# Sorted rows without the residual; expert steps gather it by token; mixing opening and row copies rearranged

**Profiler page.** The page is one execution under the profiler, slowest core; times in us unless marked ns, Lnnn a source line. Parts: engine busy times, 40 slices in busy tenths (PEclk is TensorE's granted clock), DMA queues, the critical chain, the costliest instruction groups (busy, mean ns, idle before and its releaser), DMA issues. The chain is left out here.

```text
span 1236.7 us, 27459 instructions
## 1 busy us (share of the span) xinstructions
PE 1160.2 (94%) x8858; PEld 786.5 (64%) x8867; DVE 761.7 (62%) x2126; ACT 529.7 (43%) x1123; POOL 466.0 (38%) x678
## 2 busy tenths in 40 slices
PE   8999999999999999999898799999999999999996
PEld 3546465464554645546444456666666999999996
DVE  4555667856667577675546357666673655565654
ACT  5445454544544454544442345544433333333330
POOL 3334335244252441524421122443352444444444
PEclk9999999999999999999999989999999999999998
DMA  7233324043241432323212164544445111111210
GB/s 219 74 97 105 105 76 132 18 117 108 72 116 38 117 108 67 83 58 89 70 26 70 38 194 117 187 167 156 137 154 197 50 50 54 53 50 55 57 43 9
DMA packets 114285, 115.42 MB, mean 93 GB/s; under 512 B 29868, under 2 KB 100271, under 8 KB 114096
## 3 DMA queue, kind: packets, MB, share of 16 engines
q1 hardware_dynamic: 108816, 100.53, 28.3%
q0 software_dynamic: 4432, 12.66, 2.7%
q10 hardware_dynamic: 976, 1.45, 0.4%
HBM read 53.60 MB, written 23.30 MB: 62 GB/s over the span
## 5 line engine op out<-in xcount | busy, mean ns | idle before, releaser
L960 ACT ACTIVATE probs<-ps_b 128x512 f32<-128x512 f32 (+2 forms) x352 | 174.5, 537 | 91.6 <-PE ps_b L1422 36.5
L583 POOL TENSOR_SCALAR_AFFINE_SELECT probs<-probs 128x512 f32<-128x512 f32 x128 | 81.8, 639 | 266.3 <-ACT probs L960 262.9
L2827 PE MATMUL ps_c<-keep_w,e_hT 128*128 x624 | 141.0, 379 | 0.0
L2827 PEld LDWEIGHTS ps_c<-keep_w,e_hT 128*128 128x128 f32 x624 | 115.7, 190 | 14.1
L702 DVE CUSTOM_DVE_ANT_0 ps_a<-ps_a,mask_qk 128x256 f32<-128x256 f32 x224 | 89.0, 451 | 18.8 <-PE ps_a L1246 18.7
L696 DVE TENSOR_REDUCE top<-ps_a 128x2 f32<-128x512 f32 (+1 forms) x112 | 74.2, 684 | 28.7 <-PE ps_a L1246 27.8
L2788 ACT ACTIVATE e_yT<-ps_d 128x256 f32<-128x256 f32 x39 | 14.9, 384 | 172.6 <-PE ps_d L2806 172.6
L1246 PE MATMUL ps_a<-k_rows,q_rows 96*128 96x256 bf16 (+1 forms) x512 | 84.5, 260 | 4.6 <-DVE top L702 2.7
L1801 ACT ACTIVATE e_w_now<-keep_w 128x1024 f32 x78 | 78.1, 1049 | 22.8 <-issue 22.8
L1277 PE MATMUL ps_b<-q_rows,k_rows 98*128 98x256 bf16 (+1 forms) x512 | 75.3, 260 | 0.2
L2816 PE MATMUL ps_a<-e_yT,e_w_now 128*128 128x128 f32 x640 | 74.8, 275 | 0.3 <-ACT e_yT L2788 0.3
(11 more groups left out here) (247 smaller groups left out, 2420.0 us busy)
## 6 DMA issues: line engine op xcount, KB each, us to landing
q_rows<-parts SPq DMA_DIRECT2D x96, 128.0 KB, 2.4
k_rows<-parts SPq DMA_DIRECT2D x96, 128.0 KB, 2.4
q_rows<-q_parts SPq DMA_DIRECT2D x96, 128.0 KB, 2.4
e_row<-sorted_rows SPq DMA_DIRECT2D x38, 258.0 KB, 2.7
keep_w<-in_e_w SPq DMA_DIRECT2D x16, 512.0 KB
keep_w<-in_e_w SPq DMA_DIRECT2D x8, 1024.0 KB
x_in<-in_x SPq DMA_DIRECT2D x8, 512.0 KB, 4.3
x_res<-in_x SPq DMA_DIRECT2D x8, 512.0 KB, 4.9
```

Source lines behind the costliest of these rows:

```text
L583: nc.gpsimd.affine_select(own, own, [[0, TILES], [1, P]], ALU.is_ge, keep_zero, base=0, channel_multiplier=-1).then_inc(probs_cut.sem, 1)
L960: nc.scalar.activation(probs[:, user % 2, lo:lo + width], ps_exp[:, f % 2, 0:width], ACT.Exp).then_inc(exp_done.sem, 1)
L2827: mm = nc.tensor.matmul(ps_out[:, s, 0:D], hT[:, s, f, :], w2[:, bass.ds(e * KF * D + f * D, D)], start=(f == 0), stop=(f == KF - 1))
```

**Old kernel.**

| what | value |
|---|---|
| time, median of 3 runs | 1242.06 us (1239.85 to 1243.87) |
| the profiled execution: its own time, its span | 1238.38 us, 1236.7 us |
| TensorE busy (matmul) | 1160.2 us, 94% |
| VectorE / ScalarE / GpSimd busy | 761.7 / 529.7 / 466.0 us |
| mean granted TensorE clock | 0.992 |
| mixing program begins, expert program's first matmul on a row | 685.8 us, 943.6 us |
| SyncE's four issues of the last 16 rows x 4 tiles of `x_in` (L558) | 682.22 us, 2.46 us together |
| mixing, group 0: first score matmul to group 1's first | 700.44 to 727.85 us |
| mixing, group 2: the same | 754.96 to 782.07 us |
| granted clock from 690 to 710, 710 to 730, 730 to 750 us | 0.98, 0.83, 1.00 |
| GpSimd's scatter of a result (L2731), mean of one | 1,036 ns |

**Reference program.**

```python
x = x + windowed_attention(_layernorm(x))            # 16 heads, within a sequence
x = x + cross_attention(_layernorm(x), ctx)          # 64 context rows per sequence
x = x + ffn_block(_layernorm(x))

def ffn_block(x):                                     # x read as [S=8, B=512, 256]: mixing across the 8
    y = _layer_norm(x + _mha(x), g1, be1)             # sequences at one position, 4 heads of 64
    return _layer_norm(y + _moe(y), g2, be2)

def _moe(y):
    idx = jnp.argmax(y @ Wg.T, axis=-1)               # one of 8 experts for each token
    for e in range(E):                                # relu(y @ W1[e] + b1[e]) @ W2[e] + b2[e]
        out = out + (idx == e)[:, None] * ffn_e(y)
```

**Change tried.**

- A sorted row is 260 float32 instead of 516: y and the token. The mixing program loads no x2 into the rows, and its scatter doesn't wait for such a load. The fillers and the expert program's row loads are as short.
- In the expert program GpSimd gathers the x2 rows of step j + 1 by token with an indirect transfer in step j; the sum of x2 and be2 for step j, formerly made a step ahead, is made in step j once its gather has landed, ahead of the variance.
- The probabilities of the mixing program no longer share their buffer with the expert program's rows.
- At the mixing program's opening, the norm of group 1 is done before group 0's attention, not inside it, and GpSimd adds the output bias to group 0 before it takes group 1's variance.
- Of the last copies into `x_in`, two are issued by ScalarE and two by SyncE, instead of four by SyncE.
- 50 filler matmuls instead of 66 end the mixing program.

```diff
@@ attention program, sync (L557) and scalar (after L1179)
-                for c in range(TILES):
+                for c in range(KD):
                     sp.dma_start(x_in[(B - 1) * POS:B * POS, c, :],
                                  x1_of(B)[c * POS:(c + 1) * POS, 0, :]).then_inc(group_loaded.sem, 16)
...
+                act.wait_ge(ln_done.sem, ln_done.count(B, 0))
+                act.wait_ge(x2_ready.sem, x2_ready.count(B, 1))
+                for c in range(KD, TILES):
+                    act.dma_start(x_in[(B - 1) * POS:B * POS, c, :],
+                                  x1_of(B)[c * POS:(c + 1) * POS, 0, :]).then_inc(group_loaded.sem, 16)
@@ mixing program
-ROW = 2 * D + 4
+ROW = D + 4
...
-        probs = ahead.row[:, :, 0:MH * P]
+        probs = sb("m_probs", [P, TILES, MH * P])
...
-                    if n >= 2:
-                        sent = rows_sent[n % 2]
-                        sp.wait_ge(sent.sem, sent.count(n // 2, 0))
-                    load_rows(n)
...
                 def send_rows(n, tiles=range(TILES)):
-                    loaded = rows_loaded[(n - 1) % 2]
-                    wait_apart(pool, pool_passed, loaded.sem, loaded.count((n - 1) // 2, 16 * B))
...
                 ln_first(0)
                 pool.wait_ge(consts_set.sem, CONSTS_SET)
+                for h in range(2):
+                    bias(0, h)
                 ln_first(1)
-                iteration(0)
+                ln_first(2)
                 iteration(1)
@@ mixing program, vector
                     if route:
                         post_norm_statistics(n, whole)
-                    else:
-                        ln_statistics(1)
-                    if project:
+                    if project and route:
                         dve.wait_ge(xnb_ready.sem, xnb_ready.count(n, 2))
                         ln_apply(n + 1)
...
                 ln_statistics(0)
                 ln_apply(0)
+                ln_statistics(1)
+                dve.wait_ge(xT_ready.sem, xT_ready.next(-1, KD))
+                dve.wait_ge(xnb_ready.sem, xnb_ready.count(0, 2))
+                ln_apply(1)
                 iteration(0)
@@ mixing program, tensor
                 ranks(NGROUPS)
-                keep_warm(66)
+                keep_warm(50)
@@ expert program, sync: a row's buffer is free once yb is made (was xb)
-                        sp.wait_ge(xb_ready.sem, xb_ready.count(j - UNROLL, 1))
+                        sp.wait_ge(yb_ready.sem, yb_ready.count(j - UNROLL, 1))
@@ expert program, gpsimd
+                def gather(i, u):
+
+                    j, s = i * UNROLL + u, u % 2
+                    if not (isinstance(j, int) and j < 2):
+                        wait_apart(pool, pool_passed, xb_ready.sem, xb_ready.count(j - 1, 0))
+                    wait_apart(pool, pool_passed, token_ready.sem, token_ready.count(j, 1))
+                    nc.gpsimd.indirect_dma_start(
+                        out=x_now[:, s, :], out_offset=None, in_=t["x2"].rearrange("s n d -> (s n) d"),
+                        in_offset=bass.IndirectOffsetOnAxis(ap=token[:, u % UNROLL, :], axis=0), bounds_check=B * S - 1,
+                        oob_is_err=False).then_inc(gathered[s].sem, 16)
+
+                def expert_residual(i, u):
 
                     j = i * UNROLL + u
                     e = expert_of(pool, j)
                     await_row(pool, i, u)
                     nc.gpsimd.tensor_tensor(yb[:, u % 2, :], row[:, u % UNROLL, 0:D], b2[:, bass.ds(e * D, D)],
                                             ALU.add).then_inc(yb_ready.sem, 1)
-                    nc.gpsimd.tensor_tensor(xb[:, u % 2, :], row[:, u % UNROLL, D:2 * D], be2[:, :],
-                                            ALU.add).then_inc(xb_ready.sem, 1)
+
+                def block_residual(i, u):
+
+                    s = u % 2
+                    pool.wait_ge(gathered[s].sem, gathered[s].count(i * 2 + u // 2, 16))
+                    nc.gpsimd.tensor_tensor(xb[:, s, :], x_now[:, s, :], be2[:, :], ALU.add).then_inc(xb_ready.sem, 1)
 
                 def step(i, u):
                     j, s = i * UNROLL + u, u % 2
                     if is_step(i, u + 1):
-                        residuals(i, u + 1)
+                        gather(i, u + 1)
+                        expert_residual(i, u + 1)
+                    block_residual(i, u)
                     pool.wait_ge(moments_ready.sem, moments_ready.count(j, 1))
...
-                residuals(0, 0)
+                gather(0, 0)
+                pool.wait_ge(consts_loaded.sem, 48)
+                expert_residual(0, 0)
                 rounds(pool, step)
```

More of the change, by code:

```diff
@@ L1887, in mixing_program @@
         x_loaded = signal("m_x_loaded", 16 * B, -16 * B)
-        rows_loaded = [signal(f"m_rows_loaded{side}", 16 * B) for side in range(2)]
         ln_stats = signal("m_ln_stats", TILES)
@@ L2008, in load_x @@
                                      t["x2_groups"][m, s].rearrange("(c i) d -> i c d", i=POS)).then_inc(x_loaded.sem, 16)
[L2010 to L2013, removed]
                 def load_expert(e):
@@ L2056, in _ @@
                 nc.gpsimd.memset(ones16[:, :], 1.0).then_inc(consts_set.sem, 1)
-                nc.gpsimd.memset(rows[:, :, :, 2 * D:ROW], 0.0).then_inc(consts_set.sem, 1)
+                nc.gpsimd.memset(rows[:, :, :, D:ROW], 0.0).then_inc(consts_set.sem, 1)
                 nc.gpsimd.memset(filler[:, :], 0.0).then_inc(consts_set.sem, 1)
                 pool.wait_ge(consts_set.sem, CONSTS_SET - 2)
-                nc.gpsimd.memset(filler[:, 2 * D:2 * D + 1], NO_TOKEN).then_inc(consts_set.sem, 1)
+                nc.gpsimd.memset(filler[:, D:D + 1], NO_TOKEN).then_inc(consts_set.sem, 1)
                 nc.gpsimd.tensor_scalar(b_qs[:, :], b_q[:, :], M_SCALE, None, ALU.mult).then_inc(consts_set.sem, 1)
@@ L2082, in number_rows @@
                     wait_apart(pool, pool_passed, token_next.sem, token_next.count(n, 0))
-                    nc.gpsimd.tensor_copy(rows[:, (n - 1) % 2, :, 2 * D], token[:, :]).then_inc(token_written.sem, 1)
+                    nc.gpsimd.tensor_copy(rows[:, (n - 1) % 2, :, D], token[:, :]).then_inc(token_written.sem, 1)
                     wait_apart(pool, pool_passed, token_written.sem, token_written.count(n, 1))
@@ L2100, in iteration @@
                         for h in range(2):
-                            if n > 0:
-                                pool.wait_ge(mixed_ready.sem, mixed_ready.count(n, h + 1))
+                            pool.wait_ge(mixed_ready.sem, mixed_ready.count(n, h + 1))
                             bias(n, h)
[L2104 to L2107, removed]
+                    for k, own in enumerate(post_norm_parts(n)):
+                        post_norm_rstd(n, k, own)
+                    number_rows(n)
                     if more:
@@ L2625, in expert_program @@
         yb = sb("e_yb", [P, 2, D])
+        x_now = sb("e_x_now", [P, 2, D])
         xb = sb("e_xb", [P, 2, D])
@@ L2655, in expert_program @@
         stored = [signal(f"e_stored{u}", 16) for u in range(2)]
+        gathered = [signal(f"e_gathered{u}", 16) for u in range(2)]
         passed = signal("e_waits_passed_vector", 0)
@@ L2707, in _ @@
                 nc.gpsimd.memset(eps[:, :], EPS).then_inc(consts_set.sem, 1)
-                pool.wait_ge(consts_set.sem, 2)
-                pool.wait_ge(consts_loaded.sem, 48)
-                def residuals(i, u):
+                nc.gpsimd.memset(x_now[:, :, :], 0.0).then_inc(consts_set.sem, 1)
+                wait_apart(pool, pool_passed, consts_set.sem, 3)
+                def gather(i, u):
[8 more added lines that the diff above has]
+                def expert_residual(i, u):
                     j = i * UNROLL + u
@@ L2747, in hidden @@
                     await_row(dve, i, u)
-                    nc.vector.tensor_copy(token[:, u % UNROLL, :], row[:, u % UNROLL, 2 * D:2 * D + 1]).then_inc(token_ready.sem, 1)
+                    nc.vector.tensor_copy(token[:, u % UNROLL, :], row[:, u % UNROLL, D:D + 1]).then_inc(token_ready.sem, 1)
                     for f in range(KF):
```

**Forecast.** TensorE, busy 94% of the span, was taken to bound the kernel, with gains only where it waits. -3.4 - 1 - 0.7 - 2.5 + 0.6 = -7 us gave 1235 us, between 1229.5 and 1241; faster by over 0.3% with 0.78.

**Effect.** Change in run time: -0.38%.

The changed kernel takes 1237.6 us (median; 1234.64 to 1240.48) against 1242.24 us for the kernel before, timed beside it (1239.2 to 1244.91). The ratio is 0.9962 with a 95% interval of 0.9954 to 0.997: 4.6 us faster, 0.4%. The profiled execution of the changed kernel took 1236.71 us, with a span of 1235.0 us. That is only 1.7 us less than the span before: the profiled execution of the kernel before (1238.38 us) lay 3.9 us under the median of that kernel, the one of the changed kernel 0.9 us under its own.

The account below looks back on a forecast made before the run.

Parts of the forecast that it names:

- Norm of group 1 in VectorE's idle time: Mixing program's opening: group 0's transposes wait only for ScalarE's first half of the values, about 710.3 instead of 713.7 us; 3.4 us gained.
- Clock in group 0: Mixing program, group 0: granted clock was 0.83 in the 20 us after TensorE's gap; a shorter gap gives back about 1 us.
- Split copies: Mixing program's opening: splitting the four copies of 0.6 us over two queues starts the program some 0.7 us earlier.
- Hand-over to the expert program: Between mixing and experts: half the bytes and 16 fewer fillers (3.5 us), limited by ScalarE's weight copies; 2.5 us gained.
- Steps of the expert program: Expert loop: the added transfer, about 1.04 plus 0.3 us, fits GpSimd's 2.29 us idle; TensorE still sets the 7.24 us step.
- Last step: Last expert step: the residual's sum, about 0.7 us, stands between the scatter before it and the variance; 0.6 us lost.
- The strongest way to the other side: Expert loop: a gather costs GpSimd 2.6 instead of 1.3 us, adding 0.3 us in each of 39 steps, 12 us; about 1247 us.

**Why the prediction was right in sum, and which of its terms failed.**

The prediction said 1235 us, 7 us faster, with a range of 1229.5 to 1241; measured were 1237.6 us, 4.6 us faster. Direction and range held. The largest error is a cost that the prediction didn't have at all, 3.2 us in GpSimd's closing DRAIN at the very end of the kernel. With it the terms that the profiled pair shows add up to -2.8 us, not to the -4.6 us of the medians, so that the total came within 2.4 us isn't earned by the terms alone.

**The main cause.** The gain is the opening of the mixing program. With only the earlier norm of group 1 and the split copies put into the kernel before, the ratio was 0.9955 (0.994 to 0.9971), against 0.9962 for the full change. With only the short rows, the gathers and the 50 fillers it was 0.9999 (0.9987 to 1.0012). What the change is named for, rows without the residual, moved the time by nothing that can be measured: in the trace of that kernel it gained 3.85 us between the mixing and the expert program and lost 3.9 us behind the last matmul. The earlier norm and the split copies were not run apart; in the traces the norm's part is by far the larger (3.7 us against 1.0).

**Norm of group 1 in VectorE's idle time: right.** Said: TensorE's wait in group 0 shrinks by 3.4 us, because what is left ends with ScalarE's copy of the values. It shrank from 5.44 to 2.13 us, and the row's releaser is that copy.

**Clock in group 0: right in kind, too large for the profiled pair.** Said: about 1 us more from a shorter gap. The granted clock from 710 to 730 us rose from 0.83 to 0.91, not to 1. Group 0 as a whole went from 27.41 to 23.67 us, 3.74 us, of which 3.31 us are the wait; the clock gave about 0.4 us. What the remaining low stretch costs is seen in an execution of the changed kernel with gathers of 16 columns instead of 256, whose clock stayed at 1.00 there: its group 0 took 22.3 us (699.93 to 722.26), 1.3 us less. The low stretch also moves: in the changed kernel with 66 fillers, and in that without gathers, the clock was 0.91 already from 690 to 710 us, and the way from the first statistics to group 0 took 16.1 us instead of 14.6. So one trace doesn't give the size of this term.

**Split copies: right, a little small.** Said 0.7 us, measured 1.0 us from the first copy to the first statistics (3.79 to 2.78 us).

**Hand-over to the expert program: 0.5 us too large, and wrong in part of its reason.** Said: 2.5 us, from half the bytes and from 3.5 us of removed fillers, with ScalarE's weight copies as what keeps the barrier from coming sooner. The first matmul on a row came 3.25 us sooner after the first of the last fillers, and the lower clock in the first step took 1.26 us back, so 2.0 us remained. The fillers had no part in it: with 66 of them and everything else changed, the hand-over took 19.97 us instead of 19.89 and the ratio was 0.9964. What ends the wait is GpSimd. GpSimd waits until the scattered rows have landed, then closes the program with a DRAIN of 2.68 us, and it was the last engine both times: before, that DRAIN ended at 941.75 us (TensorE's at 940.93), in the changed kernel at 935.87 us (TensorE's at 933.83, ScalarE's at 934.30). Before, the DRAIN began 5.5 us after the issue of the last scatter (933.52 to 939.07), now 3.3 us after it (929.88 to 933.19), a gain of 2.2 us; that this comes from the halved rows and fillers is argued from the order of the work, and no run varied the bytes alone. (With 66 fillers TensorE's DRAIN ended last, and the barrier opened 1.4 us later; the full clock behind it gave that back.) Another 1.0 us came because the row had landed when the barrier opened.

**Steps of the expert program: right.** Said: they stay with TensorE, as the gather's 1.34 us fit into 2.29 us of idle time. The gather took 1.32 us, 0.90 us were left, and from the second step to the last sum both kernels took 278.62 us. The strongest way to the other side, a gather of 2.6 us, didn't occur.

**Last step: right, and not enough.** Said: 0.6 us lost to the residual sum in the last step; measured 0.73 us. The step of the prediction that failed stands right behind it: the prediction priced a gather only inside the loop and put its cost at the end of the program at nothing. GpSimd closes the expert program with a DRAIN whose length grew by 82 ns for each further indirect transfer issued in the program: 3.24 us for 39, 6.43 us for 78. It is the last work that the kernel does, so the 39 gathers, which cost nothing in the loop, cost 3.2 us at the end. With the gathers alone left out it took 3.24 us again, and with gathers of a sixteenth of the bytes 6.43 us. Leaving them out brought the ratio to 0.9946 (0.9928 to 0.9964) from 0.9962, the right way, but too little to decide by the times alone. By the Trainium skill, page "VectorE: DVE Perf Modes", section "The DRAIN you can't avoid", the DRAINs of preamble and postamble are about 12 ns each on every engine. The trace agrees for those at the start of the kernel on four engines (7 to 10 ns), but GpSimd's took 0.17 us. The DRAINs of 3.24 and 6.43 us are others, issued where the kernel's own programs end, and they go by what was measured.

**The sum, put right.** -3.74 (group 0) - 1.01 (copies) - 1.99 (hand-over and first step) + 0.73 + 3.2 (behind the last sum) = -2.8 us in the profiled pair; the rest of that pair's 1.7 us is +0.73 us in the untouched attention program and +0.38 us elsewhere. The medians say 4.6 us. The pair understates the gain. Its execution of the kernel before ran at a mean granted clock of 0.992; of the 39 other executions of that kernel whose clock is on record, 34 were below that, with medians of 0.989 and 0.990 in two groups. Among the 20 executions of the changed kernel, 0.001 less of mean clock went with about 1.0 us more (an estimate by a straight line through them), so such a chance is as large as what lies between 2.8 and 4.6 us. That it is the whole of it isn't shown. The place of the low-clock stretches moves single executions too (first expert step 6.06 us in one, 4.75 us in another, with the same fillers).

That the gathers cost nothing in the loop needs them to land in time. By the Trainium skill, page "DMA: Bandwidth & Descriptors", section "Anatomy of one DMA — SWDGE (gpsimd) path", a transfer issued by GpSimd takes 2.0 us plus its bytes at 436 GB/s, an estimate of 2.3 us for 131 KB; the trace has a median of 2.8 us and 5.9 us for the slowest. All are under the 8.9 us that pass from the start of a gather (1056.64) to the sum that reads it, one step of 7.25 us later (1065.50).

**What to carry to other kernels.**

Look for an engine that sits idle ahead of the place where another engine will wait for it: 11.4 us of VectorE's idle time ended 6 us ahead of TensorE's 5.4 us wait (702.17 and 708.28 us), and an exchange of order took most of the wait away. When a transfer is moved onto GpSimd's indirect queue, price it twice, in the loop against the idle time there, and at the program's end, where its DRAIN grows with the count. Taking fillers away pays only in so far as they end after whatever else the barrier waits for, and it can cost clock behind them: 16 more or fewer made no difference here.

**What the runs showed of the hardware that was not expected.**

- GpSimd's closing DRAIN: 2.68 us for 32 indirect transfers, 3.24 us for 39, 6.43 us for 78, 82 to 84 ns each. The 6.43 us were the same for gathered rows of 1 KB and of 64 bytes, and the 2.68 us for scattered rows of 2064 and of 1040 bytes. Every transfer was issued for 128 rows, so it may as well be a price for each row.
- The granted clock at the hand-over. With TensorE idle 2.34 us ahead of the expert program (the changed kernel) and 2.20 us (the same without its gathers), the clock from 930 to 950 us was 0.91, and the first step's matmuls ran partly at the lower of the clock's two levels (1.2 and 2.4 GHz): 32 of them took 4.90 us, against 3.84 us at a clock of 1.00. With 2.89 us (gathers of 16 columns) it was 0.91 too. With 0.30 us (66 fillers) and 1.81 us (short rows, gathers and 50 fillers without the changed opening) it was 1.00. With 0.95 us at the barrier and 1.81 us more for the row (the kernel before with the changed opening alone) it was 0.91 again; with 1.13 and 0.85 us (the kernel before) 1.00.
